# The differences of a sorting network's riding words, held in PSUM instead of SBUF

## The edit

The tile `gap` of the sort phase's network, 128 x 1024 f32 (4 KB a partition), is allocated in PSUM; `mask` stays in SBUF. All instructions, their order and their waits stay as they are. In `exchange_with`, `gap` (`d`) is written by one instruction of seven, rewritten by another and read by three; in `undo` all four touch it. The key encodings and the match of the join use it as scratch too. The two later networks, which are made with `small`, are not touched.

```diff
         if small:
             self.mask, self.gap = (flat_of(t[:, :, :]) for t in self.C)
         else:
-            self.mask, self.gap = ph.sb("mask", [P, lists * SF]), ph.sb("gap", [P, lists * SF])
+            self.mask, self.gap = ph.sb("mask", [P, lists * SF]), flat_of(ph.ps("gap", (P, lists, SF))[:, :, :])
         self.sx, self.bit, self.odd, self.even = g.sx, ph.sb("bit", [P, 1], I32), g.odd, g.even
```

## The program it belongs to

```python
edge_index = jnp.stack([src, dst])
h = jnp.maximum(_layernorm(x, axis=-1), 0.0)
x = x + _L0_gnn_ref(h, edge_index, ...)            # edge softmax, sums by src, MLP
h = jnp.maximum(_layernorm(x, axis=-1), 0.0)
x = x + _L1_gnn_ref(h, ..., edge_index)            # MLP on edges with batch norm, sums by src
h = jnp.maximum(_layernorm(x, axis=-1), 0.0)
x = x + _L2_gnn_ref(h, edge_index, edge_attr_3, ...)  # two spline convolutions
h = jnp.maximum(_layernorm(x, axis=-1), 0.0)
x = x + _L3_gnn_ref(h, edge_attr_8, ...)           # three rounds of messages and a matrix
return x
```

## Where the time went without the edit

| what | value |
|---|---|
| time, median of 3 | 6052.19 us |
| profiled execution | 6036.12 us, span 6034.3 us |
| VectorE busy | 4436.9 us (74%), 8628 instructions |
| GpSimd busy | 4447.0 us (74%), 4335 instructions |
| TensorE busy | 2183.9 us (36%) |
| VectorE busy from 150 to 300 us | 143.82 of 150 us |
| VectorE busy from 900 to 1050 us | 93.87 of 150 us |

### Profiler output for the unedited kernel

One profiled execution on the slowest core, in us unless ns is written; L12 is line 12 of the kernel. 1 busy time (PEld: TensorE's weight loads), 2 busy tenths in 40 slices (PEclk: granted clock), 3 DMA queues, 4 the chain that ended last, 5 costly groups with the idle time before them and its releaser, 6 DMA issues. The chain is left out here.

```text
span 6034.3 us, 39981 instructions
## 1 busy us (share of the span) xinstructions
PE 2183.9 (36%) x7915; PEld 1440.6 (24%) x7915; DVE 4436.9 (74%) x8628; ACT 1589.7 (26%) x2988; POOL 4447.0 (74%) x4335
## 2 busy tenths in 40 slices
PE   0000000000523341002666677633357767675221
PEld 0000000000511120001444466433333434333110
DVE  9999996899488779997999688676757656663110
ACT  0000000222411131012333233255545545552000
POOL 7777777777677748777777677577767767775777
PEclk9999999999855565555888788755679889996555
DMA  1111111111277622134444334366645545553110
GB/s 46 28 28 36 29 28 32 24 26 25 80 117 122 108 59 60 50 91 131 110 110 101 54 65 64 63 101 102 100 74 89 88 74 83 87 86 76 49 47 20
DMA packets 639290, 416.98 MB, mean 69 GB/s; under 512 B 357169, under 2 KB 590548, under 8 KB 638791
## 3 DMA queue, kind: packets, MB, share of 16 engines
q0 software_dynamic: 138336, 87.62, 17.8%
q1 hardware_dynamic: 481148, 299.06, 17.0%
q10 hardware_dynamic: 19562, 27.75, 1.4%
HBM read 229.31 MB, written 187.47 MB: 69 GB/s over the span
## 5 line engine op out<-in xcount | busy, mean ns | idle before, releaser
L1015 POOL DMA_INDIRECT gin_ring<-tab,QB x784 | 788.2, 1005 | 242.0 <-issue 238.4
L1015 POOL DMA_INDIRECT c_ring<-tab,QB x784 | 772.0, 985 | 242.7 <-issue 238.3
L1989 PE MATMUL c_psU<-spline,c_hzT 97*128 97x288 f32 x1568 | 554.9, 503 | 232.3 <-DVE c_V L1944 224.1
L1678 POOL DMA_INDIRECT nodes<-H,a_out x392 | 440.1, 1123 | 175.7 <-issue 119.1
L1015 POOL DMA_INDIRECT sort_ring<-in_x_dram,sort_raw x392 | 435.1, 1110 | 119.9 <-issue 119.2
L1015 POOL DMA_INDIRECT sort_ring<-xe_tab,b_place x392 | 423.0, 1079 | 122.7 <-issue 119.2
L1015 POOL DMA_INDIRECT l_ring<-agg_tab,QA x392 | 405.2, 1034 | 119.3 <-issue 119.3
L2905 POOL DMA_INDIRECT out_dram<-out_rowr,b_out x392 | 387.5, 989 | 142.0 <-issue 119.1
L1015 POOL DMA_INDIRECT c_ring<-a_tab,b_place x392 | 392.8, 1002 | 121.7 <-issue 110.6
L1015 POOL DMA_INDIRECT l_ring<-in_x_dram,a_own x376 | 370.7, 986 | 118.8 <-issue 114.3
L1989 PEld LDWEIGHTS c_psU<-spline,c_hzT 97*128 97x128 f32 x1568 | 342.7, 233 | 363.9 <-issue 198.1
(11 more groups left out here) (637 smaller groups left out, 7638.0 us busy)
## 6 DMA issues: line engine op xcount, KB each, us to landing
a_tab<-l_rows SPq DMA_DIRECT2D x49, 468.0 KB, 3.1
tab<-c_rows SPq DMA_DIRECT2D x147, 128.0 KB, 2.1
x_lin<-c_ring SPq DMA_DIRECT2D x49, 256.0 KB, 3.1
c_din<-dst_lin SPq DMA_DIRECT2D x98, 128.0 KB, 3.3
c_ring<-tab SPq DMA_DIRECT2D x98, 128.0 KB, 3.0
c_ring<-tab,QB POOLq DMA_INDIRECT x784, 3.3
dst_lin<-c_yd SPq DMA_DIRECT2D x98, 128.0 KB, 2.8
c_xin<-x_lin SPq DMA_DIRECT2D x98, 128.0 KB, 4.0
```

What stands on the lines that cost most here:

```text
L1015: pool.indirect_dma_start(out=ring[:, at + j, :], out_offset=None, in_=table, in_offset=bass.IndirectOffsetOnAxis(ap=idx[:, w:w + 1], axis ...
L1678: pool.indirect_dma_start(out=g.nodes2, out_offset=bass.IndirectOffsetOnAxis(ap=A.out[:, w:w + 1], axis=0), in_=Z[:, w, :], in_offset=None ...
L1989: ins = pe.matmul(self.psU[i % 2][:, t, 0:288], self.hzT[c % 2][:, (2 * i + t) * P:(2 * i + t + 1) * P], w[:, :, :].rearrange("p o j -> p ...
```

## Measured

Run time stayed within half a per cent, down by 0.31%.

The kernel after takes 6033.27 us (median of 9 runs, 6018.55 to 6041.31), the kernel before beside it 6050.12 us (9 runs): a ratio of 0.9969, 95% interval 0.9960 to 0.9977, so 0.31% faster by that ratio; the medians lie 17 us apart.

A forecast was written before the change was run, and what follows sets the result against it. GpSimd's 784 gathers, one behind the other, were taken to bound the phase. VectorE's time was expected unchanged and freer gathers to gain 3 us, 14 us at most, giving 6049 us, with a range of 6030 to 6064 us.

The forecast's parts named there:

- VectorE's time does not count there: Sort phase: VectorE looks full but later idles 50.8 us, 44.1 us in one wait for ScalarE; GpSimd's 784 gathers bound it.
- The operand's own price: Some 210 VectorE instructions on `gap`: time unchanged; even 60 ns more per PSUM write, 13 us, fits the idle time.
- Which instructions let a gather through: Exchanges and way back: if only two-SBUF-input instructions block gathers, three of seven and three of four stop doing so.
- The size: Sort phase's gathers: 66 at some 0.2 us each, 14 us at most; most counted as lost, 3 us gained.
- The likeliest case: Whole kernel: time within 0.2% of before, chance 0.69.
- the cap of 14 us: Gathers during roughly 130 free instructions of 0.73 us, 96 us or 66 gathers, saving some 0.2 us each.
- the loss at the boundary: Exchanges and way back: blocking instructions follow free ones, the gather waits again there; most of 14 us lost, 3 us left.
- The other side: Between about 230 and 560 us: new mix stretches each of about 230 gathers by another 0.07 us, giving 6068 us.

## Review

### Why the prediction was right, and where it went wrong

**VectorE's time does not count there: right.** The prediction said that VectorE looks full during the sorts but waits later, 50.8 us in all, and that GpSimd's gathers bound the phase. With ten more VectorE instructions (about 12.8 us) after the join, the phase ended where it had, and only VectorE's wait shrank, from 26.0 us to 13.8.

**The operand's own price: nearly right.** It expected no change of VectorE's time. 128x512 instructions on two tensors that write PSUM mostly take 699 to 700 ns and those that only read it 686 to 687, against 691 to 693 with all operands in SBUF. The tensor-scalar instructions that write `gap` became slower (last section), which the prediction did not count. VectorE was 1.8 us late by 237 us and 6.9 us by 965 us, and its wait for ScalarE took that up.

**Which instructions let a gather through: right.** It supposed that only instructions with two SBUF inputs hold gathers up. The instructions meant are those of the exchanges (passes of seven) and of the join's way back (passes of four: difference, product with the mask, add, subtract). Take the moment 0.13 us after a gather's start; a gather that finds its way free lasts 0.94 us. Before, 76 gathers had, at that moment, a product with the mask, an add or a subtract of the exchanges or the way back running, and 74 of them lasted over 0.985 us. After, with one operand of those in PSUM, 1 of 93 did. The differences, which write PSUM but read two SBUF operands, still held gathers up in the way back, 13 of 15. Two of them, in the kernel after (L558 is the difference):

```profile
500.39 0.70 DVE L558 TENSOR_TENSOR sort_gap<-sort_xw 128x512 f32<-128x512 f32 x1
500.72 1.17 POOL L1015 DMA_INDIRECT sort_ring<-in_x_dram,sort_raw  x1 [0.30 <-issue]
503.30 0.70 DVE L558 TENSOR_TENSOR sort_gap<-sort_xw 128x512 f32<-128x512 f32 x1
503.45 1.35 POOL L1015 DMA_INDIRECT sort_ring<-in_x_dram,sort_raw  x1 [0.30 <-issue]
```

In the exchanges, though, only 2 of 33 gathers that met a difference were late. At 25 of the 31 others the difference had begun at most 0.17 us before the moment, at the remaining six it was in its last 0.02 us; so a gather also gets through an instruction with two SBUF inputs that has only just begun. With the difference left in SBUF and only the product written to PSUM, 30 of 36 gathers that met a product were late, and 3 of 52 that met an add or subtract: it is the operands read that matter, not the result. The Trainium skill, page "SBUF — State Buffer", section "Who interferes with whom", says the same: a VectorE instruction with two SBUF inputs contends with a GpSimd instruction that reads SBUF, and one with at most one such input, outside the modes that use both ports, does not. The trace agrees, with the 74 of 76 and the 1 of 93 above.

**The size: wrong, and this is the step that failed.** The prediction said that the free instructions are followed by blocking ones, at whose boundary the gather waits again, and counted 3 us, with 14 us at most. The likeliest case, no change beyond 0.2%, therefore missed: the kernel is 0.31% faster, a case that was given a chance of 0.19. That 6033.27 us lies in the range of 6030 to 6064 is owed to the margin of the range and not to the sum: the cap of 14 us below the 6052 us it started from ends at 6038. Two things were mis-sized. The cap counted only gathers that run during a freed instruction, at 0.2 us each; but the gathers around them also move to better places, and one that meets a blocking minimum in the exchanges now loses 0.10 us instead of 0.20. And the loss at the boundary was taken as a share, while it is a matter of whole gathers: a pass of seven instructions lasts 5.1 us and a free gather with its issue 1.25 us, so four fit, and three freed instructions are just enough to let four in. Before, each gather took two VectorE instructions, 1.45 us, three and a half a pass. Four gathers cost 5.1 us instead of 5.8, 0.7 us a pass; over 29 passes that is 20 us (an estimate), and the traces show 16.8 us from the exchanges.

That whole gathers decide is shown by the kernel in which the difference stayed in SBUF: two freed instructions of seven gave 169 gathers between 232 and 467 us, against 167 before and 182 with three, and a ratio of 1.0007 (0.9997 to 1.0017). The way back, four instructions of 2.9 us, has room for two gathers either way, and gave 0.8 us. Another 1.1 us, which the prediction did not count, came before 40 us from the first key encoding, where the same operand moved.

**The main cause, then:** three of the seven VectorE instructions of each exchange read one operand from PSUM and no longer hold up GpSimd's gathers. The first 392 gathers take 416.2 us instead of 435.1, the last is issued at 538.0 us instead of 557.4, the phase ends 17.8 us earlier, and the kernel, whose GpSimd goes from one set of gathers to the next, gains 17 us. With the exchanges alone changed the last was issued at 540.5 us and the ratio was 0.9974. Other SBUF addresses are no part of it: with an unused tile in the old place the ratio was 0.9967.

**The other side** that the prediction named was gathers stretched by 0.07 us. That did not occur; the mean of the set fell from 1110 ns to 1062.

### What to carry to other kernels

When GpSimd issues indirect DMAs beside a busy VectorE, look in the timeline for issues that start in step with VectorE's instructions and last longer than alone; that lockstep is a price, and it counts if GpSimd sets the end. Putting into PSUM one operand of VectorE's two-tensor instructions frees them, and placing only their result there does not. Size it by how many whole issues fit into a repeated pass of instructions, since here two freed instructions of seven gave nothing where three gave 16.8 us.

### What the runs showed of the hardware that was not expected

Tensor-scalar instructions of f32 or int32 took longer once they wrote PSUM. The line that writes `gap` in the first encoding, before and then after (groups of instructions from 15 to 30 us):

```profile
L286 DVE TENSOR_SCALAR sort_gap<-sort_key 98x1024 f32<-98x1024 int32 x1 | 0.7, 686 | 0.0
```

```profile
L286 DVE TENSOR_SCALAR sort_gap<-sort_key 98x1024 f32<-98x1024 int32 x1 | 1.2, 1221 | 0.0
```

It went from 686 to 1221 ns for 98x1024 elements. The Trainium skill, page "VectorE: DVE Perf Modes", section "Why PSUM operands drop a tier", puts this down to the mode that uses both SBUF ports, which a PSUM operand rules out, so that f32 falls to its base rate; the 1221 ns, near the 1220 ns of the two-tensor instructions of that size, agree. Only a few such instructions exist here, all on VectorE, which had 50.8 us of idle time to take them up.

The kernel after varies more than before on the first chip: 22.8 us from the fastest to the slowest run, against 5.4 us. That need not be the change's doing: on the second chip the kernel before varied by 17.9 us over 24 runs, and the four changed kernels by 6.6 to 11.2. In the traces of the six kernels the next phase begins 573.8 to 576.0 us after the last gather of the first set, but the later stage of 784 `c_ring` gathers takes from 1042.8 us (first to last start, in the kernel with the unused tile) to 1051.8 us (in the one with two freed instructions of seven). What sets that stays open.
